# Expert weights and routing inside the attention steps, first expert units inside the last tiles' steps

## What was changed

All loops over attention steps and expert groups are written out, so that a step's number is known. The weights are transposed, rounded and reduced to remainders in ten portions, at steps 5 to 9 and 14 to 17, with bank 6 as their place in PSUM. The routing is done four times, for four tiles each: at steps 8 to 10 and 12 to 14 for the first eight tiles, between units 1 and 17 of group 0 for the third four, and from unit 4 of group 1 to unit 2 of group 2 for the last four. The sigmoid is an exponential on ScalarE, a sum on GpSimd and a reciprocal on VectorE. Nine units of group 0 stand between the parts of the three drain steps (`DRAIN_UNITS`), with two PSUM banks each for products and shares in place of three up to unit 11. Buffers move to make room: the units' buffers lie where the queries, the weights as loaded and the attention's operands were.

```diff
@@ -41,8 +41,6 @@
 IN_SLOTS = 6
 LAGS = 3
 WEIGHTS = 2 * NC // 4
-EARLY_TILES = range(NT - TPG)
-LATE_TILES = range(NT - TPG, NT)
...
-        def att_steps(eng, step):
-
-            for s in range(ATT_SLOTS):
-                step(0, s)
-            with eng.Fori(1, NT // ATT_SLOTS) as q:
-                for s in range(ATT_SLOTS):
-                    step(q, s)
-            for s in range(LAGS):
-                step(NT // ATT_SLOTS, s)
+        def att_steps(step):
+
+            for n in range(NT + LAGS):
+                step(n // ATT_SLOTS, n % ATT_SLOTS)
 
         class Tile:
 
...
-        def ffn_steps(eng, unit, tail):
-
-            for c in range(NC):
+        WEIGHT_GROUPS = ((0, 4), (4, 4), (8, 2), (10, 4), (14, 4), (18, 4), (22, 4), (26, 4), (30, 4), (34, 2))
+        WEIGHTS_AT = {5: (0,), 6: (1,), 7: (2,), 8: (3,), 9: (4,), 14: (5,), 15: (6,), 16: (7, 8), 17: (9,)}
+
+        def weights_of(n, part, do):
+
+            for k in WEIGHTS_AT.get(n, ())[part:part + 1]:
+                do(k)
+
+        def routed_at(n):
+
+            return (n - 2 * TPG + 1) // TPG if n % TPG == TPG - 1 and n >= 2 * TPG - 1 else None
+
+        def units_of(unit, n, half):
+
+            for c in range(DRAIN_UNITS[2 * (n - NT) + half], DRAIN_UNITS[2 * (n - NT) + half + 1]):
                 unit(0, c)
-            with eng.Fori(1, NG) as g:
-                for c in range(NC):
-                    unit(g, c)
+
+        def ffn_steps(unit, tail, behind=0):
+
+            for n in range(DRAIN_UNITS[-1] - behind, NG * NC):
+                unit(n // NC, n % NC)
             tail()
 
         LAG = 5
         X1T = (5, 7, 7, 7)
-        SHARE_UNITS = (3, 9, NC - 2)
-        H_BANKS, SHARE_BANKS, DOWN, FIN = (0, 1, 6), (2, 3, 7), 4, 5
+        DOWN, FIN = 6, 7
+        LOGITS_G3, ROUTE_G3 = (0, 13), (1, 1)
+        DRAIN_UNITS = (0, 1, 2, 3, 5, 7, 9)
+        SHARE_UNITS = {2: (1, 2), 3: (2, 4)}
+
+        def h_bank(g, c):
+
+            return (0, 1)[c % 2] if g == 0 and c < 12 else (0, 1, 4)[c % 3]
+
...
+            return (2, 3)[c % 2] if g == 0 and c < 12 else (2, 3, 5)[c % 3]
...
+            def scores(g):
+
+                pool.wait_ge(act_sig, g + 1)
+                tt(r_a[2], r_a[2], one_col[:, 0:1].broadcast_to([P, n_e]), ALU.add).then_inc(pool_plus1, 1)
+
+            def biased(g):
+
+                pool.wait_ge(dve_score, g + 1)
+                tt(r_a[1].rearrange("p (t e) -> p t e", e=E), r_a[0].rearrange("p (t e) -> p t e", e=E),
+                   over(eb_b[:, :], [P, TPG, E], 1), ALU.add).then_inc(pool_biased, 1)
+
+            def weights_rest(k):
+
+                n, count = WEIGHT_GROUPS[k]
+                pool.wait_ge(act_whi, 2 * k + 2)
+                tt(weight(n, count, 1), nat[:, n:n + count, :].rearrange("p c m -> p (c m)"), f32(weight(n, count, 0)), ALU.subtract).then_inc(pool_wlo, 1)
+
+            ROUTE_POOL = {ROUTE_G3: lambda: (scores(3), biased(3))}
...
+            def route(g):
+
+                act.wait_ge(pe_lg, g + 1)
+                if g:
+                    act.wait_ge(dve_r, g * N_ROUTER)
+                activation(r_a[2], bank(7)[:, 3 * P:4 * P], ACT.Exp, scale=-1.0).then_inc(act_sig, 1)
+
+            def weights_rounded(k):
+
+                n, count = WEIGHT_GROUPS[k]
+                act.wait_ge(pe_wffn, k + 1)
+                activation(nat[:, n:n + count, :].rearrange("p c m -> p (c m)"), bank(6)[:, 0:count * P], ACT.Copy).then_inc(act_whi, 1)
+                activation(weight(n, count, 0), bank(6)[:, 0:count * P], ACT.Copy).then_inc(act_whi, 1)
+
+            def shares(g):
+
+                act.wait_ge(pe_ct, g + 1)
+                at_bank = bank(DOWN if g < 2 else FIN)
+                activation(comb_t[:, g * TG:(g + 1) * TG], at_bank[0:3 * E, TG // 2:TG].bitcast(BF16), ACT.Copy).then_inc(act_ct, 1)
...
+                    units_of(unit, n, 0)
+                weights_of(n, 0, weights_rounded)
...
+            def router_score(g):
+
+                dve.wait_ge(pool_plus1, g + 1)
+                nc.vector.reciprocal(r_a[0], r_a[2]).then_inc(dve_score, 1)
+
...
+            pieces = {}
+            for g, at_step in ((0, 8), (1, 12)):
+                pieces[at_step] = [lambda g=g: router_score(g), lambda g=g: (router_sums(g), router_groups(g))]
+                pieces[at_step + 1] = [lambda g=g: (router_cut(g), router_experts(g))]
+                pieces[at_step + 2] = [lambda g=g: (router_shares(g), router_parts(g))]
+            routing = (router_score, router_sums, router_groups, router_cut, router_experts, router_shares, router_parts)
+            unit_pieces = {at: (lambda piece=piece, g=g: piece(g)) for g, units in ((2, ((0, 1), (0, 3), (0, 5), (0, 8), (0, 11), (0, 14), (0, 17))),
+                                                                                   (3, ((1, 4), (1, 6), (1, 8), (1, 12), (1, 15), (2, 0), (2, 2)))) for at, piece in zip(units, routing)}
...
+                for piece in pieces.get(n, ()):
+                    piece()
+                if n >= NT:
+                    units_of(unit, n, 1)
...
+            def up(g, c):
+
+                if g == 0 and c == 0:
+                    pe.wait_ge(dve_v, 2 * NT)
+                    pe.wait_ge(pool_wlo, 5)
+                    pe.wait_ge(pool_x2lo, TPG)
+                if (g, c) == (0, 12):
+                    pe.wait_ge(act_ot, 2 * NT)
+                if g and c == 0:
+                    pe.wait_ge(pool_x2lo, (g + 1) * TPG)
+                if last_user(h_bank, g, c, NC):
+                    pe.wait_ge(dve_inner, last_user(h_bank, g, c, NC))
+                toks = slice(g * TG, (g + 1) * TG)
+                split(bank(h_bank(g, c)), (weight(c, 1, 0), weight(c, 1, 1)), (x2t_hi[:, toks], x2t_lo[:, toks])).then_inc(pe_h, 1)
+
...
             def step(q, s):
                 t, t1, t2, t3, t4 = (Tile(q, s, lag) for lag in range(LAGS + 2))
+                n = q * ATT_SLOTS + s
+                if n == 5:
+                    pe.wait_ge(in_ffn, 96)
+                    pe.wait_ge(act_ctxt, t1.n(2, 2))
+                    tr(bank(6)[:, P:P + E], gate_nat[:, :], ident[0:E, 0:E])
                 if t.live:
 
                     pe.wait_ge(in_ctx[t.slot], (t.q + 1) * 16)
                     if some(t1.n(2, 2)):
                         pe.wait_ge(act_ctxt, t1.n(2, 2))
+                    if n == 6:
+                        pe.wait_ge(act_gate, 1)
+                    if n - 1 in WEIGHTS_AT:
+                        pe.wait_ge(act_whi, 2 * WEIGHTS_AT[n - 1][-1] + 2)
+                    if n in (11, 15):
+                        shares(n // TPG - 2)
                     tr(bank(6)[:, 0:P], ctx_sl[t.slot][:, :], ident).then_inc(pe_ctxt, 1)
                     if s % 2 == 0:
 
...
+                def weights_turned(k):
+
+                    if t.live:
+                        pe.wait_ge(act_ctxt, t.n(2, 2))
+                    elif k:
+                        pe.wait_ge(act_whi, 2 * k)
+                    if n == 15:
+                        pe.wait_ge(act_ct, 2)
+                    if k == 0:
+                        pe.wait_ge(act_gate, 1)
+                    first, count = WEIGHT_GROUPS[k]
+                    for i in range(count):
+                        last = tr(bank(6)[:, i * P:(i + 1) * P], nat[:, first + i, :], ident)
+                    last.then_inc(pe_wffn, 1)
+
+                weights_of(n, 0, weights_turned)
+                if n >= NT:
+                    units_of(unit, n, 0)
                 if t.live:
 
...
```

More of the change, by code:

```diff
@@ L380, in _, with norm_rstd @@
             rstd(3, dve_stat2, pool_c2, pool_r2)
[L382 to L388, removed]
+            def norm_rstd(g):
+                pool.wait_ge(dve_fmv, g * TPG + TPG)
+                tt(fnm[:, :], fmv[:, :, 0], minus[:, 0:TPG], ALU.mult)
+                tt(frs[:, :], fmv[:, :, 1], eps[:, 0:TPG], ALU.add).then_inc(pool_fv, 1)
+                pool.wait_ge(pool_fv, g * 2 + 1)
+                tt(frs[:, :], frs[:, :], powh[:, 0:TPG], ALU.pow).then_inc(pool_fv, 1)
+                pool.wait_ge(pool_fv, g * 2 + 2)
+                tt(fnm[:, :], fnm[:, :], frs[:, :], ALU.mult).then_inc(pool_frs, 1)
@@ new lines, in _, with marks, unit @@
+            ROUTE_POOL = {ROUTE_G3: lambda: (scores(3), biased(3))}
+            def marks():
+                nc.gpsimd.memset(r_a[7], 1.0).then_inc(pool_marks, 1)
+                nc.gpsimd.memset(r_g[9], 1.0).then_inc(pool_marks, 1)
+                pool.wait_ge(pool_marks, 2)
+                for mark, n in ((r_a[7], E), (r_g[9], G)):
+                    nc.gpsimd.memset(mark.rearrange("p (t n) -> p t n", n=n)[:, :, 0:1], 0.0).then_inc(pool_marks, 1)
+            def unit(g, c):
+                pool.wait_ge(act_inhi, g * NC + (c + 1))
+                if some(g * NC + (c + 1 - 3)):
+                    pool.wait_ge(pe_down, g * NC + (c + 1 - 3))
+                tt(in_lo[c % 3], inner_sl[c % IN_SLOTS], f32(in_hi[c % IN_SLOTS]), ALU.subtract).then_inc(pool_inlo, 1)
```

(218 more changed lines are left out.)

374 lines of the change are left out of this document (113 added, 261 removed).

## The program it belongs to

```python
x = layernorm(x + long_conv(layernorm(x)))
x = layernorm(x + cross_attention(x, ctx))          # 16 heads, causal
logits = x @ gate_w.T                               # 32 experts, 8 groups of 4
scores = sigmoid(logits); sc = scores + e_bias
group_scores = top_k(sc.reshape(T, 8, 4), 2)[0].sum(-1)
group_idx = top_k(group_scores, 4)[1]               # 4 of 8 groups stay
masked = where(score_mask > 0, sc, 0.0)
topk_idx = top_k(masked, 6)[1]                      # 6 experts for a token
w = take(scores, topk_idx); combine = 2.5 * w / w.sum(-1)
h = relu2(x @ up_w) * combine                       # 32 experts of 64
out = layernorm(x + h @ down_w + relu2(x @ sh_up.T) @ sh_down.T)
```

## Baseline

| | |
|---|---|
| median of three runs | 414.3 us |
| the profiled execution: its own time, its span | 415.41 us, 413.6 us |
| TensorE busy, share of the span | 355.7 us, 86% |
| VectorE busy | 302.2 us, 73% |
| GpSimd busy | 239.7 us, 58% |
| ScalarE busy | 216.3 us, 52% |
| mean granted clock of TensorE | 0.952 |

### Profiler output for the unedited kernel

How to read it: one execution, slowest core, us unless ns; L and a number is a source line. 1 busy time by engine, 2 the same in 40 slices (tenths; PEclk the granted TensorE clock), 3 DMA queues, 4 the chain that set the end, 5 groups by cost and what they waited for, 6 DMA issues and landing times.

```text
span 413.6 us, 9988 instructions
## 1 busy us (share of the span) xinstructions
PE 355.7 (86%) x3665; PEld 289.6 (70%) x3665; DVE 302.2 (73%) x621; ACT 216.3 (52%) x448; POOL 239.7 (58%) x265
## 2 busy tenths in 40 slices
PE   0499687999999999999999967577779999999991
PEld 0345576899989999998999957445456776776760
DVE  3869767567666767666766568789998898888861
ACT  3444556453543546353544375363537687686771
POOL 0499826363535355462535476634448797897891
PEclk9999898999999999999999968868989999999997
DMA  3991000000000000000000000000000000000000
GB/s 91 362 266 28 7 8 8 8 8 4 11 5 10 6 6 6 6 0 0 0 0 0 2 0 2 0 2 0 0 1 1 2 1 25 0 16 9 0 25 25
DMA packets 11835, 9.86 MB, mean 24 GB/s; under 512 B 1401, under 2 KB 10402, under 8 KB 11810
## 3 DMA queue, kind: packets, MB, share of 16 engines
q1 hardware_dynamic: 11810, 9.53, 8.1%
HBM read 8.48 MB, written 1.05 MB: 23 GB/s over the span
## 4 chain that ended last, share of the span: by engine, by line
PE 44%; DVE 24%; POOL 14%; issue 8%; ACT 6%; DMA 1%; SPq 1%; DVEq 0%; POOLq 0%; ACTq 0%
PE psum L1001 6%; PE psum L1002 5%; PE psum L1003 5%; POOL att_a L431 5%; POOL att_a L407 4%; PE psum L1152 4%; PE psum L1174 4%; PE psum L1244 3%; DVE att_a L948 3%; PE psum L1245 3%; PE psum L1246 3%; PE psum L1266 2%; ACT att_a L546 2%; DVE cst L865 2%; PE psum L1032 2%
## 5 line engine op out<-in xcount | busy, mean ns | idle before, releaser
L458 POOL TENSOR_TENSOR parts<-att_b,parts 128x512 fp32r<-128x512 f32 x72 | 92.0, 1291 | 38.1 <-ACT parts L620 30.1
L599 ACT ACTIVATE att_a<-psum 128x512 f32<-128x512 f32 x72 | 42.9, 599 | 35.1 <-PE psum L1003 34.3
L1001 PE MATMUL psum<-parts 128*128 (+2 forms) x160 | 52.4, 328 | 4.2 <-ACT att_d L527 3.1
L961 DVE SCALAR_TENSOR_TENSOR att_b<-psum,att_a 128x512 f32<-128x512 f32 x72 | 49.4, 691 | 4.0 <-ACT att_a L599 0.9
L948 DVE TENSOR_TENSOR att_a<-psum,att_a 128x512 f32<-128x512 f32 x64 | 44.0, 688 | 11.0 <-ACT att_a L599 7.1
L620 ACT ACTIVATE parts<-att_b 128x512 fp32r<-128x512 f32 x72 | 44.9, 625 | 11.1 <-DVE att_b L961 11.1
L1002 PE MATMUL psum<-parts 128*128 (+2 forms) x160 | 49.8, 311 | 0.0
L1003 PE MATMUL psum<-parts 128*128 (+2 forms) x160 | 49.7, 310 | 0.0
L431 POOL TENSOR_TENSOR att_a<-att_a,cst 128x1024 f32<-128x1024 f32 x16 | 30.5, 1904 | 32.0 <-DVE cst L911 32.0
L400 POOL TENSOR_TENSOR lnst<-lnst,eps 128x1 f32<-128x1 f32 x16 | 3.0, 189 | 72.2 <-DVE lnst L886 72.2
L1244 PE MATMUL psum<-parts 128*128 128x512 f32 x72 | 40.1, 556 | 1.5 <-POOL parts L458 0.8
(11 more groups left out here) (203 smaller groups left out, 843.3 us busy)
## 6 DMA issues: line engine op xcount, KB each, us to landing
x_sb<-x SPq DMA_DIRECT2D x4, 256.0 KB, 6.3
ctx<-ctx SPq DMA_DIRECT2D x16, 64.0 KB, 1.8
out<-att_d SPq DMA_DIRECT2D x4, 256.0 KB, 2.3
cst<-consts SPq DMA_DIRECT2D x1, 560.0 KB, 6.6
att_a<-L_xattn_Wq SPq DMA_DIRECT2D x1, 512.0 KB
att_a<-L_xattn_Wkv SPq DMA_DIRECT2D x1, 512.0 KB
att_c<-L_xattn_Wkv SPq DMA_DIRECT2D x1, 512.0 KB, 6.6
bv_b<-L_xattn_bkv SPq DMA_DIRECT2D x1, 512.0 KB, 8.0
```

The source lines that it names most:

```text
L458: tt(in_lo[c % 3], inner_sl[c % IN_SLOTS], f32(in_hi[c % IN_SLOTS]), ALU.subtract).then_inc(pool_inlo, 1)
L599: activation(relu_sl[c % 3], bank(H_BANKS[c % 3]), ACT.Relu).then_inc(act_relu, 1)
L961: stt(inner_sl[c % IN_SLOTS], bank(H_BANKS[c % 3]), 0.0, once, ALU.max, ALU.mult).then_inc(dve_inner, 1)
L1001: mm(out, w[0], v[0], start=True, stop=False)
```

## Measured

Run time went up by 6.2%.

The changed kernel took 439.47 us, the kernel before beside it 413.83 (medians of four runs each); the ratio is 1.0624, 95% interval 1.0598 to 1.065. The change makes the kernel 6.2% slower; 404 us had been forecast.

What follows compares the result with a forecast made beforehand. TensorE was taken to bound the attention, VectorE the stretch after it, then TensorE again. Attention ending at 245 us, drain 28, VectorE's units 66, last units 53 and end 12 made 404 us; 392 to 413 was to hold it 8 times in 10.

Steps and rivals of the forecast that it cites:

- the first term of its sum: Attention steps: attention ends 6 us later, at 245 us, from added TensorE work and routing pieces exceeding VectorE's free time.
- VectorE is a third idle in the attention, so routing fits there: Attention steps: two routing chains move into VectorE's free time, in pieces of 6 us where under 4 us are free.
- What TensorE waits for: Attention steps: 36 transposes and logits on full TensorE, plus VectorE pieces overrunning free time, make attention end 6 us later.
- The other side: Attention: in-order routing and weight pieces stall TensorE 1.5 us in each of nine steps, 13 us, giving 417; slower: chance 0.12.
- The drain with nine units, 28 us: Drain after attention: nine units there let VectorE and TensorE both work; the drain takes 28 us.
- VectorE bounds the units to unit 2 of group 2, 66 us: From drain to unit 2 of group 2: 29 units at 1.38 us, 27 us of routing and norms, 66 on VectorE.
- four tiles' routing costs nearly what twelve do: Routing on VectorE: four tiles cost 18 us too, so two chains left outside attention take 36 us where 40 were.
- The last 33 units and the end, 65 us: Last 33 units run at TensorE's 1.6 us each, 53 us; the end after the last unit keeps its 12.

## Afterwards

### Why the prediction was wrong

The forecast was 404 us, the measured time 439.5. The main cause of the outcome is the first term of its sum: the attention was to end 6 us later, and its sixteen tiles took 28.3 us longer (199.2 us against 170.9 from the first to the last max reduction). The routing of the first eight tiles was put into VectorE's list in lumps behind each tile's max, and the transposition of its results at the head of TensorE's list in two later steps. With all but the last five VectorE operations of each of these routings left out the kernel took 420.7 us; with the transposition moved to a later place in its step as well 414.4, the time of the kernel before (414.3 beside it), and its attention was 3.2 us longer than before. With all of the routing done, but in small runs and with the transposition later, it took 420.7 us too.

- *VectorE is a third idle in the attention, so routing fits there.* The idle time was true (33.70 of 50 us busy), and much of the chain does fit: with the transposition later, the routing in lumps cost 17.7 us (432.1 against 414.4 with it left out), and cut into runs of one to four operations in VectorE's gaps, its scores made on VectorE alone, 6.3 us (420.7). The forecast priced the lumps by the free time of a step: pieces of 6 us where 4 are free. That step failed. In the steps from 149 to 196 us of the kernel before the gaps are waits of 0.2 to 1.2 us that the other engines end, and a lump behind the max fills none of them; it delays the values, sums and norm that TensorE needs. A step of 9.4 us became 15.3, while TensorE did 10.95 us of work in it and VectorE 10.40.
- *What TensorE waits for.* The forecast had only TensorE's added work and VectorE's overrun. It missed the transposition of the shares ahead of the context tile's, two waits of 4.0 us for the last routing operation. With the shares' transposition moved behind that of the attention weights the kernel took 432.1 us, 7.4 less. It also missed that GpSimd's sum for the scores queues behind a 1.91 us subtraction; VectorE waits 2.8 us there, twice. With the scores made on VectorE alone, and the lump where it was, the kernel took 438.2 us, which is no gain clear of the noise.
- *The other side.* The forecast named stalls of 1.5 us in each of nine steps, 417 us, as the strongest way to a slower kernel. That mechanism was the right one, and its size was off: the stalls came in steps with routing or shares, 5 to 6 us in each short one and 1 to 2 in the long ones, and cost 28 us, not 13; steps with weights alone grew by 0.6 us at most. Weights, logits, shares and written-out loops together cost about 3.2 us of attention.
- *The drain with nine units, 28 us.* From the last max to the end of the ninth unit the forecast's terms give 38 us (from 235 to 273), and on VectorE it took 40.2, to 298.1. The drain's last norm and six of the nine units were done at 286.8 already; then 6 us of the third routing stood ahead of the other three.
- *VectorE bounds the units to unit 2 of group 2, 66 us.* The mechanism was right, the size somewhat off: it took 72.9 us. The forecast's own parts, 29 units at 1.38 us and 27 us of routing and norms, add up to 67 and not 66, and between the ninth unit and the last 33 there are 30 and not 29. Of VectorE's 68.9 busy us in it, 39.1 are the units' two operations, where 40 had been given; the other 29.8 are the late routing and 2.5 us of norms and sum, where 27 had been given; and 4.0 us it waited, where nothing had been. With the late routing left out, but for the last five operations of each chain, the kernel took 412.9 us, 26.6 less than the changed one. That four tiles' routing costs nearly what twelve do was right: the two late ones took 36 us of VectorE's time, as forecast. From the last max to the end the forecast's terms give 169 us, 15.7 less than before; it took 179.5, and the gain was 5.2.
- *The last 33 units and the end, 65 us.* It took 66.4 us, at TensorE's full rate, as forecast.

By the terms: 22 us too little for the attention, 2 for the drain with its nine units, 7 for VectorE's stretch, 1 for the rest, together 33 of the 35 us missed; the launch's time lies 2 us above the span that the terms are read from.

Why a small operation takes long is seen in pairs such as these of the kernel after, VectorE beside GpSimd:

```profile
183.42 1.90 POOL L488 TENSOR_TENSOR att_a<-att_a,cst 128x1024 f32<-128x1024 f32 x1 [1.52 <-DVE cst L1023]
...
183.90 1.45 DVE L880 TENSOR_SCALAR r<-r 128x4 f32<-128x4 f32 x1
```

```profile
297.86 1.28 POOL L455 TENSOR_TENSOR parts<-nat,parts 128x512 fp32r<-128x512 f32 x1 [5.74 <-PE psum L1179]
297.98 1.31 DVE L868 TENSOR_TENSOR u_sb<-u_sb,cst 128x128 f32<-128x128 f32 x1
```

Four values in each partition took 1.45 us and ended at 185.35, GpSimd's at 185.32; the second, 0.28 us elsewhere (350.45 us), took 1.31. The units' two operations, which read PSUM, took 0.68 to 0.69 us each under the same GpSimd work. The Trainium skill (SBUF — State Buffer, Who interferes with whom) states that a VectorE instruction with two SBUF inputs contends with a GpSimd instruction that reads SBUF, that one in a mode that uses two ports contends with GpSimd too, and that whichever issues first blocks the other in full. The trace agrees, with the two ends 0.03 us apart in the first pair and 0.15 in the second. No run here took GpSimd's work away to show it by itself, so how much of the late routing's 36 us, or of the early routing's cost, is such waiting stays open.

What also stays open: with the routing in small runs the attention is still 8.4 us longer than before, of which about 3.2 are the weights and the rest. Whether other places in the lists would win the remaining 5 us wasn't tried.

### What to carry to other kernels

Free time of an engine in a tightly coupled loop is no room for a lump: it lies in gaps, here of 0.2 to 1.2 us, and an in-order engine turns whatever stands ahead of the next link of the loop into delay for all. Cut a dependent chain into runs no longer than the gap where each is put, and set what consumes its result (here a transposition) where it is surely ready, not at the head of a step. When the steps are longer and neither engine of a pair is full in them, look in the waits for the place in the list, not for the amount of work.

### What the runs showed of the hardware

- TensorE's idling cost twice: after a wait of 4.02 us matmuls of 512 columns took 0.63 us in place of 0.39, and the granted clock of three steps with waits (151 to 197 us) was 0.92, 0.87 and 0.88, against 1.00 in the same steps before. With the routing spread, where TensorE's longest wait in these steps was 1.8 us, it was 1.00.
- A VectorE operation on 128x4 values took 0.17 us (305.63 us in the kernel after) or 1.45 us (183.90 us), by whether GpSimd's elementwise operation had begun before it.
- Writing out all loops moved 0.48 MB by the instruction queue in place of 0.25, and did not show in the steps: up to tile 8's max the two kernels were 1.5 us apart.
